# Thirteen looked-up tables kept resident, gathers paced by lookups, and products in runs of 32 rows: an embedding and interaction kernel on eight cores

## The chip, the cores and the metric

One Trainium2 chip, all eight cores. Each core computes 256 rows of the batch of 2048; there is no traffic between cores. The metric is the device time of the slowest core in microseconds.

## The reference

```python
# 26 tables of 1000, 1250, 12500 or 125000 rows x 128; ids is (2048, 26); dense is (2048, 128)
e = stack([tbl_t[ids[:, t]] for t in range(26)], axis=1)
combined = concatenate([dense[:, None, :], e], axis=1)             # 27 vectors of 128 a row
inter = einsum('bfd,bgd->bfg', combined, combined)[:, iu, ju]      # 351 pairs above the diagonal
h = concatenate([dense, inter, dense], axis=1)                     # 607 columns
h = maximum(h @ W_top1 + b_top1, 0)                                # 512
h = maximum(h @ W_top2 + b_top2, 0)                                # 256
y = h @ W_top3                                                     # 1
```

All of it is in fp32.

## The kernel before

**Two ways to fetch a vector.** Thirteen tables (nine of 1000 rows, "small", and four of 1250, "large") are looked up: the whole table is loaded into `tab`, its rows spread over 128 partitions in 8 or 10 parts, and TensorE multiplies each part with a matrix of ones and zeros (`onehot`) of 256 columns, so that the sum over the parts is the table's vector for each of the 256 rows. The other 13 tables are gathered: GpSimd issues 26 indirect DMAs (13 tables, two tiles of 128 rows) into `emb`, and TensorE transposes what they bring, in eight batches of 4, 3, 3, 3, 4, 3, 3, 3 gathers.

**A lookup.** The ids of a pair of tables are spread over the partitions by a matmul (`spread_ids`, L434); ScalarE subtracts each partition's first row (`relative_ids`, L347); VectorE compares with 0 to 7 or 0 to 9 (`one_hots`, L273) for both tables of a pair at once. The first `WHOLE` tables, 0 and 1, are multiplied in whole fp32 (L452), which takes two records a part. The others are split: ScalarE writes a high half (`high_table`, L356), VectorE the rest (`low_table`, L281), and TensorE adds two single-pass matmuls per part (L455, L456). ScalarE then copies the looked-up vectors out of PSUM (`copy_looked_up`, L360). Table 0 is a pair of its own; the others are paired (1, 2), (3, 4) and so on to (11, 12). Three pairs have room in `tab` and in `onehot`, three halves in `tab_hi` and `tab_lo`, and two lookups in PSUM.

**Loads.** SyncE issues in this order: gather ids, looked-up ids, pair 0, pair 1, the dense rows, pairs 2 to 6, the weights. A pair that reuses a place in `tab` waits until the pair three before is done with it (L229, L231). The weights come as one transfer of 128 rows of 22.5 KB. A gather from the seventh on waits for a number of lookups (`lookups_before`): gather 6 for the first, the last gather for the thirteenth.

**The order on each engine is written out by hand.** TensorE: four spreads, the transposes of the dense rows (L551), three spreads, then lookups with a batch of transposes after each two or so (`transposes`, L470). VectorE copies batches 1, 3, 5 and 7 of the transposed vectors out of PSUM (L287), between its one-hot rows and low halves; ScalarE copies batches 0, 2, 4 and 6 (L365). VectorE zeroes `zpair` ahead of its first one-hot rows.

**Products and layers.** `vec` holds the 27 vectors of each of the 256 rows. `row_products` (L477) multiplies them, row by row, 26 by 26, two records a row; four rounds of 64 rows fill one PSUM bank each. ScalarE and VectorE each copy half of a round into `zpair` (L370, L292). Layer 1 adds the dense part (`layer1_dense`, L483) and seven steps of products for each of four blocks of 128 outputs and each of the two tiles (`layer1_pair`, L488, two records each). The dense blocks stand between the products of rounds 0 and 1; 14 of tile 0's 28 layer-1 steps stand one by one between the products of round 3, four rows after each:

```python
for g in range(HALF):
    row_products(3, g)
    if g < 2 * STEPS:
        layer1_pair(0, g // STEPS, g % STEPS)
```

The other 14 and tile 1's 28 follow, then layer 2 (L534) and layer 3 (L541, L543).

Of the kernel before, what the change touches and what calls it, by code (L numbers as in the profile page):

```python
# [10 lines left out]
I32 = mybir.dt.int32  # L11
# [3 lines left out]
P = 128  # L15
# [23 lines left out]
PAIRS = [(0, 1)] + [(j, j + 2) for j in range(1, NH, 2)]  # L39
PAIR_BUFFERS = 3  # L40

WHOLE = 2
# [19 lines left out]

AT_ONCE = 6
# [7 lines left out]

W2_AT = (2 + STEPS) * H1
SMALL_AT = W2_AT + N1 * H2
W_COLS = SMALL_AT + N1 + 2 * N2

# [5 lines left out]
def pair_of(j):  # L81
    return next(u for u, (a, b) in enumerate(PAIRS) if a <= j < b)

# [19 lines left out]
def build(nc, dense, ids, hot_ids, small_tables, large_tables, tables, weights, y):  # L103
    ctx = ExitStack()
    with ctx:
# [9 lines left out]
        idx = sb("idx", [P, len(GATHERS)], I32)  # L115
# [7 lines left out]
        tab = sb("tab", [P, PAIR_BUFFERS, 2, LARGE_PARTS * DIM])  # L123
# [3 lines left out]
        dense_rows = sb("dense_rows", [P, TILES, DIM])  # L127
        emb = sb("emb", [P, len(GATHERS), DIM])
        vec = sb("vec", [P, ROWS_CORE, VECS])
        zpair = sb("zpair", [P, TILES, STEPS, QUADS, GROUPS])  # L130
        ws = sb("ws", [P, W_COLS])


        dense_t = dense_rows[:, :, :].rearrange("d i (s t) -> d i s t", s=QUADS)
        h1 = tab[:, 0, 0, 0:N1 * ROWS_CORE].rearrange("p (n b) -> p n b", n=N1)
        h2 = tab[:, 1, 0, 0:N2 * ROWS_CORE].rearrange("p (n b) -> p n b", n=N2)
        ys = tab[0:1, 2, 0, 0:ROWS_CORE]
# [3 lines left out]
        w2s = ws[:, W2_AT:SMALL_AT].rearrange("p (n h) -> p n h", n=N1)  # L141
        b1s = ws[:, SMALL_AT:SMALL_AT + N1]
        b2s = ws[:, SMALL_AT + N1:SMALL_AT + N1 + N2]
        w3s = ws[:, SMALL_AT + N1 + N2:W_COLS]

# [9 lines left out]
        ids_in = sem("ids_in")  # L155
        hot_ids_in = sem("hot_ids_in")
        pair_in = [sem(f"pair{u}_in") for u in range(len(PAIRS))]
        dense_in = sem("dense_in")
# [34 lines left out]
        def table(j):  # L193
            u = pair_of(j)
            return tab[:, u % PAIR_BUFFERS, j - PAIRS[u][0], 0:parts_of(j) * DIM]

# [10 lines left out]
        def copied_batches(bank, upto):  # L207

            return sum(k % 2 == bank for k in range(upto + 1))
# [11 lines left out]
        def _(sp):  # L221
            def load_pair(u):
                a, b = PAIRS[u]
                if u >= PAIR_BUFFERS:

                    c = PAIRS[u - PAIR_BUFFERS][1]
                    sp.wait_ge(looked_up, min(c, WHOLE))
                    if c > WHOLE:
                        sp.wait_ge(lo_set, c - WHOLE)  # L229
                from_tables = small_tables[:, a:b, :] if b <= NS else large_tables[:, a - NS:b - NS, :]  # L230
                sp.dma_start(tab[:, u % PAIR_BUFFERS, 0:b - a, 0:parts_of(a) * DIM],  # L231
                             from_tables).then_inc(pair_in[u], 16)
# [14 lines left out]
        def _(pool):  # L247
# [7 lines left out]
            pool.wait_ge(ids_in, 16)  # L255
# [9 lines left out]
        def _(dve):  # L265
# [362 lines left out]
```

## Time and profile before

| | us |
|---|---|
| median of 3 runs | 108.73 (107.39 to 109.67) |
| the profiled execution | 104.98 |
| its slowest core, 7: first to last instruction | 103.2 |
| its fastest core, 1 | 93.4 |
| busy on core 7: TensorE matmuls, VectorE, ScalarE, GpSimd | 80.2, 50.1, 38.9, 31.8 |
| moved by DMA, core 7 | 12.22 MB |

The profile is of one execution. Busy times are sums over an engine's instructions on core 7. A row of the chain of waits says when a piece began, how long it lasted and what it was: work on an engine, a transfer waited for, or "issue", time in which nothing that the profile shows was waited for. A matmul in fp32 appears as two records. A row of a timeline has the start, the length, the engine, the line, the operation with its output and inputs, how often it stands there in a row, and in brackets the idle time ahead of it and what ended it.

### The profile page before, as it was taken

What the parts mean: (1) busy time and instruction counts of PE and PEld (TensorE: products, weight loads), DVE (VectorE), ACT (ScalarE), POOL (GpSimd) and SP (SyncE); (2) the same over time, 40 slices, a digit from 0 to 9 for tenths busy, and PEclk for the clock granted to TensorE, in tenths of its full rate; (3) what the DMA queues carried; (4) which work ended last, traced back from release to release, by engine and by line L of the source; (5) the groups of instructions that cost most, each with busy time, mean ns of one, the idle gap of its engine ahead of it and who ended that gap; (6) DMA issues with size and microseconds to landing.
All of it is one profiled execution on the core that took longest, in us unless ns stands there. A gap on an engine that the chain in (4) does not pass through costs nothing.

```text
span 103.2 us, 2143 instructions; the slowest of 8 cores (93.4 to 103.2 us)
## 1 busy us (share of the span) xinstructions
PE 80.2 (78%) x917; PEld 69.3 (67%) x917; DVE 50.1 (49%) x115; ACT 38.9 (38%) x74; POOL 31.8 (31%) x34
## 2 busy tenths in 40 slices
PE   0240079999994299992879988975999999999992
PEld 0320067788993399991779975655676679999950
DVE  0399100944069995899996700786500017001111
ACT  5080049042979008686157241745500016011010
POOL 3779800033747206786533860000000000000000
PEclk9999999999999755999999999999555555699999
DMA  1899960018799969999920011000000000000000
GB/s 10 118 289 270 302 229 13 0 11 302 199 281 275 329 174 274 361 290 385 393 92 6 25 51 32 3 6 0 6 6 0 0 0 0 6 0 0 0 0 0
DMA packets 2949, 12.22 MB, mean 118 GB/s; under 512 B 718, under 2 KB 988, under 8 KB 2556
## 3 DMA queue, kind: packets, MB, share of 16 engines
q1 hardware_dynamic: 2108, 10.39, 32.7%
q0 software_dynamic: 832, 1.71, 5.7%
q8 instruction: 7, 0.11, 0.4%
q14 instruction: 2, 0.02, 0.1%
HBM read 12.09 MB, written 0.00 MB: 117 GB/s over the span
## 4 chain that ended last, share of the span: by engine, by line
PE 67%; DMA 20%; DVE 4%; issue 4%; SPq 2%; ACT 1%
PE h_ps L488 21%; DMA dense_rows<-in_dense 11%; PE hot_ps L452 9%; DMA emb<-in_tbl,idx 9%; PE hot_ps L455 9%; PE hot_ps L456 8%; PE tr_ps L477 5%; PE hot_ps L477 3%; PE hot_ps L534 3%; PE tr_ps L470 3%; DVE onehot L273 3%; PE h_ps L483 2%; PE h_ps L434 2%; DVE tab_lo L281 1%; SPq L231 1%
## 5 line engine op out<-in xcount | busy, mean ns | idle before, releaser
L260 POOL DMA_INDIRECT emb<-in_tbl,idx x26 | 30.9, 1189 | 29.5 <-PE hot_ps L456 13.1
L455 PE MATMUL hot_ps<-onehot,tab_hi 128*128 128x256 f32 x96 | 26.4, 309 | 5.4 <-DVE tab_lo L281 5.3
L456 PE MATMUL hot_ps<-onehot,tab_lo 128*128 128x256 f32 x96 | 25.4, 299 | 0.0
L455 PEld LDWEIGHTS hot_ps<-onehot,tab_hi 128*128 128x128 f32 x96 | 20.1, 209 | 5.9 <-issue 3.8
L488 PE MATMUL h_ps<-zpair,ws 128*128 128x128 f32 x112 | 22.6, 356 | 0.0
L281 DVE TENSOR_TENSOR tab_lo<-tab,tab_hi 128x1024 fp32r<-128x1024 f32 (+1 forms) x11 | 14.4, 1325 | 13.8 <-ACT tab_hi L356 13.8
L273 DVE TENSOR_SCALAR onehot<-hot_rel 128x512 fp32r<-128x512 f32 (+1 forms) x60 | 20.3, 409 | 0.0
L456 PEld LDWEIGHTS hot_ps<-onehot,tab_lo 128*128 128x128 f32 x96 | 20.1, 210 | 0.0
L488 PEld LDWEIGHTS h_ps<-zpair,ws 128*128 128x128 f32 x112 | 18.4, 246 | 0.8
L360 ACT ACTIVATE vec<-hot_ps 128x256 f32<-128x256 f32 x13 | 9.0, 692 | 21.1 <-PE hot_ps L456 14.4
L356 ACT ACTIVATE tab_hi<-tab 128x1024 fp32r<-128x1024 f32 (+1 forms) x11 | 12.8, 1166 | 0.0
L292 DVE COPY zpair<-tr_ps 26x112 f32<-26x112 f32 (+1 forms) x16 | 4.3, 266 | 12.2 <-PE tr_ps L477 12.0
L452 PE MATMUL hot_ps<-onehot,tab 128*128 128x256 f32 x32 | 9.8, 478 | 0.0
L452 PEld LDWEIGHTS hot_ps<-onehot,tab 128*128 128x128 f32 x32 | 7.8, 248 | 1.8 <-issue 0.2
L370 ACT ACTIVATE zpair<-tr_ps 26x112 f32<-26x112 f32 (+1 forms) x16 | 3.9, 247 | 12.5 <-PE tr_ps L477 12.3
L292 DVE COPY zpair<-hot_ps 26x112 f32<-26x112 f32 (+1 forms) x16 | 4.3, 266 | 6.8 <-PE hot_ps L477 6.6
L477 PEld LDWEIGHTS tr_ps<-vec 128*26 128x26 f32 x256 | 4.0, 116 | 4.9 <-issue 4.7
L477 PE MATMUL tr_ps<-vec 128*26 128x26 f32 x256 | 5.9, 209 | 1.7 <-issue 1.7
L434 PE MATMUL h_ps<-hot_ids_r,picks 13*128 13x256 f32 x13 | 3.5, 434 | 4.4 <-DVE hot_ids_r L303 4.4
L551 PE MATMUL tr_ps<-ident,dense_rows 128*128 128x128 f32 x2 | 0.7, 448 | 7.3 <-DMA dense_rows<-in_dense 7.3
L434 PEld LDWEIGHTS h_ps<-hot_ids_r,picks 13*128 13x128 f32 x13 | 2.9, 320 | 4.7 <-issue 4.7
L370 ACT ACTIVATE zpair<-hot_ps 26x112 f32<-26x112 f32 (+1 forms) x16 | 3.9, 247 | 4.2 <-PE hot_ps L477 4.0
(36 smaller groups left out, 48.5 us busy)
## 6 DMA issues: line engine op xcount, KB each, us to landing
tab<-in_small_tables SPq DMA_DIRECT2D x4, 1024.0 KB, 11.6
ws<-in_weights SPq DMA_DIRECT2D x1, 2820.0 KB
tab<-in_large_tables SPq DMA_DIRECT2D x2, 1280.0 KB, 8.5
tab<-in_small_tables SPq DMA_DIRECT2D x1, 512.0 KB
emb<-in_tbl,idx POOLq DMA_INDIRECT x26, 7.6
dense_rows<-in_dense SPq DMA_DIRECT2D x1, 128.0 KB, 10.9
idx<-in_ids SPq DMA_DIRECT2D x1, 13.0 KB, 1.7
hot_ids_i<-in_hot_ids SPq DMA_DIRECT2D x1, 13.0 KB
```

The source lines that it names most:

```text
L260: nc.gpsimd.indirect_dma_start(emb[:, m, :], None, tables[GATHERS[m][1]], bass.IndirectOffsetOnAxis(idx[:, m:m + 1], 0)).then_inc(emb_in[k ...
L273: last = nc.vector.tensor_scalar(onehot[:, u % PAIR_BUFFERS, k, 0:b - a, :], hot_rel[:, a:b, :], float(k), None, ALU.is_equal)
L281: nc.vector.tensor_tensor(tab_lo[:, n, cols], table(j), tab_hi[:, n, cols], ALU.subtract).then_inc(lo_set, 1)
L292: last = nc.vector.tensor_copy(out, from_ps)
L356: nc.scalar.activation(tab_hi[:, n, cols], table(j), ACT.Copy).then_inc(hi_set, 1)
L360: nc.scalar.activation(vec[:, :, j], hot_ps[j % 2][:, 0:ROWS_CORE], ACT.Copy).then_inc(hot_copied, 1)
L434: last = nc.tensor.matmul(h1_ps[u % N1][:, (j - a) * ROWS_CORE:(j - a + 1) * ROWS_CORE], picks[:, j:j + 1].broadcast_to([NH, P]), hot_ids_ ...
L452: last = nc.tensor.matmul(out, table(j)[:, cols], one.bitcast(F32), start=(k == 0), stop=(k == parts - 1))
L455: nc.tensor.matmul(out, tab_hi[:, n, cols], one, start=(k == 0), stop=False)
L456: last = nc.tensor.matmul(out, tab_lo[:, n, cols], one, start=False, stop=(k == parts - 1))
L477: last = nc.tensor.matmul(gram_ps[r][s * SLOT:s * SLOT + OTHER, g * OTHER:(g + 1) * OTHER], row[:, 0:OTHER], row[:, 1:VECS], start=True, s ...
L488: last = nc.tensor.matmul(h1_ps[n][:, i * P:(i + 1) * P], w1p[:, t, n * P:(n + 1) * P], zpair[:, i, t, :, :], start=False, stop=done)
```

## The change

**Loads.** All thirteen looked-up tables get room of their own in `tab`, and SyncE issues them with no wait in six transfers (1, 2, 3, 3, 2 and 2 tables). The looked-up ids go first; second comes one transfer, `own`, of 1148 bytes a partition, with the dense rows, the gather ids, the biases and the last layer's weights. The other weights come as pieces of 2 KB. In DRAM each table is one block.

**Lookups.** Only table 0 is looked up in whole fp32 (`WHOLE = 1`). `onehot` has room for two pairs instead of three, and `zpair` takes the memory of `hot_rel`, so it is zeroed after the last lookup's relative ids are used. The spreads and relative ids of the later pairs move between the first lookups. A batch of transposes stands one lookup later or so. ScalarE copies all batches but number 5 (counted from 0) out of PSUM; before it was every other one. GpSimd's waits are as before, but for the ids, which are now in `own`.

**Products.** Batch 6 is transposed after round 0, batch 7 after round 1, followed by the four dense blocks together. Then come runs of 32 rows of products (rounds 2 and 3) and, between them, tile 0's layer-1 steps in four runs of seven.

```diff
-PAIRS = [(0, 1)] + [(j, j + 2) for j in range(1, NH, 2)]
-PAIR_BUFFERS = 3
-
-WHOLE = 2
+LOADS = [(0, 1), (1, 3), (3, 6), (6, NS), (NS, NS + 2), (NS + 2, NH)]
+PAIRS = [(0, 1)] + [(j, min(j + 2, NH)) for j in range(1, NH, 2)]
+PAIR_BUFFERS = 2
+
+WHOLE = 1
 PART_BUFFERS = 3
...
+DVE_BATCHES = (5,)
...
-        tab = sb("tab", [P, PAIR_BUFFERS, 2, LARGE_PARTS * DIM])
+        tab = sb("tab", [P, table_at(NH)])
...
+        zpair = (hot_rel[:, :, :].rearrange("p j b -> p (j b)")[:, 0:TILES * STEPS * P]
+                 .rearrange("p (i t s g) -> p i t s g", i=TILES, t=STEPS, s=QUADS))
...
-            sp.dma_start(idx[:, :], ids).then_inc(ids_in, 16)
             sp.dma_start(hot_ids_i[:, :], hot_ids).then_inc(hot_ids_in, 16)
-            load_pair(0)
-            load_pair(1)
-            sp.dma_start(dense_rows[:, :, :], dense.rearrange("(i p) d -> p i d", p=P)).then_inc(dense_in, 16)
-            for u in range(2, len(PAIRS)):
-                load_pair(u)
-            sp.dma_start(ws[:, :], weights).then_inc(weights_in, 16)
+            sp.dma_start(own[:, :], own_rows).then_inc(own_in, 16)
+            for u, (a, b) in enumerate(LOADS):
+                from_tables = small_tables[a:b] if b <= NS else large_tables[a - NS:b - NS]
+                sp.dma_start(tab[:, table_at(a):table_at(b)].rearrange("p (j c) -> p j c", j=b - a),
+                             from_tables.rearrange("j p c -> p j c")).then_inc(tables_in[u], 16)
+            sp.dma_start(ws[:, :].rearrange("p (c n) -> p c n", n=BANK),
+                         weights.rearrange("c p n -> p c n")).then_inc(weights_in, 16)
...
-            pool.wait_ge(ids_in, 16)
+            pool.wait_ge(own_in, 16)
...
-            nc.vector.memset(zpair[:, :, :, :, :], 0.0).then_inc(zpair_zeroed, 1)
             one_hots(0)
             one_hots(1)
+            low_table(1)
             low_table(2)
             one_hots(2)
             low_table(3)
             low_table(4)
-            copy_vectors(1)
             one_hots(3)
...
             one_hots(5)
-            copy_vectors(3)
             low_table(9)
             low_table(10)
             one_hots(6)
             low_table(11)
+            low_table(12)
             copy_vectors(5)
-            low_table(12)
             dve.wait_ge(weights_in, 16)
             nc.vector.tensor_tensor(w1d, w1d, ws[:, H1:2 * H1], ALU.add).then_inc(w1_added, 1)
+            nc.vector.memset(zpair, 0.0).then_inc(zpair_zeroed, 1)
             dve.wait_ge(zpair_zeroed, 1)
-            copy_products(0)
-            copy_vectors(7)
-            copy_products(1)
-            copy_products(2)
-            copy_products(3)
+            for r in range(len(ROUNDS)):
+                copy_products(r)
...
             copy_looked_up(12)
             copy_vectors(6)
             act.wait_ge(zpair_zeroed, 1)
-            act.wait_ge(weights_in, 16)
-            for r in range(len(ROUNDS)):
-                copy_products(r)
+            copy_products(0)
+            copy_products(1)
+            copy_vectors(7)
+            copy_products(2)
+            copy_products(3)
...
+            spread_ids(0)
+            spread_ids(1)
+            dense_transposes()
+            spread_ids(2)
+            spread_ids(3)
             look_up(0)
+            spread_ids(4)
             look_up(1)
+            spread_ids(5)
+            look_up(2)
             transposes(0)
-            look_up(2)
             look_up(3)
+            look_up(4)
             transposes(1)
-            look_up(4)
+            spread_ids(6)
             look_up(5)
+            look_up(6)
             transposes(2)
-            look_up(6)
             look_up(7)
+            look_up(8)
             transposes(3)
-            look_up(8)
             look_up(9)
+            look_up(10)
             transposes(4)
-            look_up(10)
-            transposes(5)
             look_up(11)
             look_up(12)
+            transposes(5)
...
+            half_products(0, 0)
+            half_products(0, 1)
             transposes(6)
-            tile0_products()
-            tile1_products()
-            for n in range(2, N1):
-                layer1_pairs(0, n)
+            half_products(1, 0)
+            half_products(1, 1)
+            transposes(7)
+            pe.wait_ge(w1_added, 1)
+            pe.wait_ge(rel_set, len(PAIRS))
+            for n in range(N1):
+                layer1_dense(n)
...
+            half_products(2, 0)
+            pe.wait_ge(gram_copied_act, 2)
+            pe.wait_ge(gram_copied_dve, 2)
+            layer1_pairs(0, 0)
+            half_products(2, 1)
+            layer1_pairs(0, 1)
+            half_products(3, 0)
+            layer1_pairs(0, 2)
+            half_products(3, 1)
+            layer1_pairs(0, 3)
```

ScalarE's order, in which its further copies stand:

```python
relative_ids(0); relative_ids(1); relative_ids(2); relative_ids(3)
high_table(1); high_table(2); copy_dense(); relative_ids(4)
copy_looked_up(0); high_table(3); copy_looked_up(1); high_table(4); copy_looked_up(2)
high_table(5); relative_ids(5); copy_vectors(0); copy_looked_up(3); high_table(6)
copy_looked_up(4); high_table(7); copy_vectors(1); copy_looked_up(5); high_table(8)
relative_ids(6); copy_looked_up(6); high_table(9); copy_vectors(2); copy_looked_up(7)
high_table(10); copy_looked_up(8); high_table(11); copy_vectors(3); copy_looked_up(9)
high_table(12); copy_looked_up(10); copy_vectors(4); copy_looked_up(11); copy_looked_up(12)
copy_vectors(6)
```

## Rows read from the trace of the kernel before

**Rows 1.** The list of cores: span and mean granted clock.

```profile
core 4: 95.3 us, clock 0.964
...
core 7: 103.2 us, clock 0.883
```

**Rows 2.** The chain of waits, core 7: start us, us, what.

```profile
2.58 10.93 DMA dense_rows<-in_dense
...
15.83 9.69 PE hot_ps L452 x32
...
26.07 0.12 PE hot_ps L456
...
37.40 0.21 PE hot_ps L455
...
42.75 9.26 DMA emb<-in_tbl,idx
```

**Rows 3.** Timeline of VectorE, core 7: start us, us, line, operation, count.

```profile
4.56 1.55 DVE L304 MEMSET zpair<- 128x1792 f32 x1 [0.32 <-issue]
...
33.99 2.35 DVE L281 TENSOR_TENSOR tab_lo<-tab,tab_hi 128x1024 fp32r<-128x1024 f32 x2
36.26 2.77 DVE L273 TENSOR_SCALAR onehot<-hot_rel 128x512 fp32r<-128x512 f32 x8
...
42.75 3.59 DVE L273 TENSOR_SCALAR onehot<-hot_rel 128x512 fp32r<-128x512 f32 x10
...
46.99 2.89 DVE L281 TENSOR_TENSOR tab_lo<-tab,tab_hi 128x1280 fp32r<-128x1280 f32 x2
```

**Rows 4.** Timeline of ScalarE, core 7.

```profile
22.10 0.69 ACT L360 ACTIVATE vec<-hot_ps 128x256 f32<-128x256 f32 x1 [4.29 <-PE hot_ps L452]
22.55 1.09 ACT L356 ACTIVATE tab_hi<-tab 128x1024 fp32r<-128x1024 f32 x1
...
39.78 0.94 ACT L365 ACTIVATE vec<-tr_ps 128x384 f32<-128x384 f32 x1
```

**Rows 5.** The chain of waits of core 4, from 60 us.

```profile
61.01 0.55 PE hot_ps L477 x40
...
69.85 0.85 PE tr_ps L477 x57
...
78.52 0.42 PE h_ps L488 x2
...
79.18 9.57 PE h_ps L488 x84
88.75 3.04 PE hot_ps L534 x14
```

**Rows 6.** Timeline of ScalarE, core 4, from 79 us.

```profile
79.26 2.06 ACT L370 ACTIVATE zpair<-tr_ps 26x112 f32<-26x112 f32 x8 [6.55 <-PE tr_ps L477]
```

**Rows 7.** Timelines of GpSimd and then VectorE, core 6.

```profile
30.51 1.09 POOL L260 DMA_INDIRECT emb<-in_tbl,idx  x1 [0.30 <-issue]
...
42.83 8.00 POOL L260 DMA_INDIRECT emb<-in_tbl,idx  x1 [0.30 <-issue]
...
48.53 1.49 DVE L281 TENSOR_TENSOR tab_lo<-tab,tab_hi 128x1280 fp32r<-128x1280 f32 x1
```

**Rows 8.** Landings: core 0 weights, table 0; core 7 pair 1; core 0 gathers.

```profile
ws<-in_weights SPq DMA_DIRECT2D x1, 2820.0 KB, 18.8
...
tab<-in_small_tables SPq DMA_DIRECT2D x1, 512.0 KB, 4.9
...
DMA to landing us min/median/max: 9.4/9.4/9.4
...
DMA to landing us min/median/max: 2.5/7.5/10.9
```

**Rows 9.** Timeline of TensorE, core 7, with the idle time ahead.

```profile
35.35 0.55 PE L455 MATMUL hot_ps<-onehot,tab_hi 128*128 128x256 f32 x1 [3.34 <-DVE tab_lo L281]
```

**Rows 10.** The page of core 7: rate of the transfers in 40 slices.

```profile
GB/s 10 118 289 270 302 229 13 0 11 302 199 281 275 329 174 274 361 290 385 393 92 6 25 51 32 3 6 0 6 6 0 0 0 0 6 0 0 0 0 0
```

More of the change, by code:

```diff
@@ L100, in pair_rows, with build @@
     return rows
-def build(nc, dense, ids, hot_ids, small_tables, large_tables, tables, weights, y):
+def build(nc, own_rows, hot_ids, small_tables, large_tables, tables, weights, y):
     ctx = ExitStack()
@@ L113, in sem @@
             return ctx.enter_context(nc.semaphore(name))
-        idx = sb("idx", [P, len(GATHERS)], I32)
+        own = sb("own", [P, OWN_COLS])
         hot_ids_i = sb("hot_ids_i", [NH, ROWS_CORE], I32)
@@ L153, in build @@
         y_ps = gram_ps[N2][0:1, 0:ROWS_CORE]
-        ids_in = sem("ids_in")
+        own_in = sem("own_in")
         hot_ids_in = sem("hot_ids_in")
-        pair_in = [sem(f"pair{u}_in") for u in range(len(PAIRS))]
-        dense_in = sem("dense_in")
+        tables_in = [sem(f"tables{u}_in") for u in range(len(LOADS))]
         emb_in = [sem(f"emb{k}_in") for k in range(NB)]
@@ L436, in spread_ids, with dense_transposes @@
                 last.then_inc(spread, 1)
+            def dense_transposes():
+                pe.wait_ge(own_in, 16)
+                for i in range(TILES):
+                    last = nc.tensor.transpose(tr_ps[0][:, i * P:(i + 1) * P], dense_rows[:, i, :], ident[:, :])
+                last.then_inc(dense_tr_ready, 1)
             def look_up(j):
@@ L480, in row_products, with half_products @@
                     last.then_inc(gram_ready, 1)
+            def half_products(r, part):
+                for g in range(part * HALF // 2, (part + 1) * HALF // 2):
+                    row_products(r, g)
             def layer1_dense(n):
-                nc.tensor.matmul(h1_ps[n][:, 0:ROWS_CORE], w1d[:, n * P:(n + 1) * P], dense_t[:, :, :, :],
+                nc.tensor.matmul(h1_ps[n][:, 0:ROWS_CORE], w1d[:, n * P:(n + 1) * P], dense_t,
                                  start=True, stop=False)
-            def layer1_pair(i, n, t):
-                done = i == TILES - 1 and t == STEPS - 1
-                last = nc.tensor.matmul(h1_ps[n][:, i * P:(i + 1) * P], w1p[:, t, n * P:(n + 1) * P],
-                                        zpair[:, i, t, :, :], start=False, stop=done)
-                if done:
-                    last.then_inc(h1_ready, 1)
@@ L520, in layer1_pairs @@
-            def layer1_pairs(i, n):
-                if i == 1:
-                    pe.wait_ge(gram_copied_act, 4)
-                    pe.wait_ge(gram_copied_dve, 4)
-                for t in range(STEPS):
-                    layer1_pair(i, n, t)
+            def layer1_pairs(i, n):
+                for t in range(STEPS):
+                    last = nc.tensor.matmul(h1_ps[n][:, i * P:(i + 1) * P], w1p[:, t, n * P:(n + 1) * P],
+                                            zpair[:, i, t, :, :], start=False, stop=(i == TILES - 1 and t == STEPS - 1))
+                if i == TILES - 1:
+                    last.then_inc(h1_ready, 1)
@@ L610 @@
         ids = arr["ids"][rows]
+        gather_ids = np.stack([ids[i * P:(i + 1) * P, GATHERED[g]] for i, g in GATHERS], axis=1)
         own = {
-            "dense": arr["r_dense_features"][rows],
-            "ids": np.stack([ids[i * P:(i + 1) * P, GATHERED[g]] for i, g in GATHERS], axis=1),
+            "own": np.concatenate([*arr["r_dense_features"][rows].reshape(TILES, P, DIM),
+                                   np.ascontiguousarray(gather_ids).view(w1.dtype), smalls], axis=1),
             "hot_ids": ids[:, HOT].T,
@@ L621 @@
     y = nc.dram_tensor("y", (ROWS_CORE, 1), F32, kind="ExternalOutput").ap()
-    build(nc, ap["dense"], ap["ids"], ap["hot_ids"], ap["small_tables"], ap["large_tables"],
+    build(nc, ap["own"], ap["hot_ids"], ap["small_tables"], ap["large_tables"],
           [ap[f"tbl_{t}"] for t in GATHERED], ap["weights"], y)
```

135 lines of the change are left out of this document (57 added, 78 removed).

## The prediction

> **What bounds the kernel now.** The list of cores comes first: the profiled execution took 104.98 us, its slowest core (7) spans 103.2 and core 4, whose clock stayed up longest, 95.3 [rows 1]. So 1.8 us lie outside the span, and the median of the runs (108.73) stands for a slowest core 108.73 - 1.8 - 95.3 = 11.6 us behind an undisturbed one. I work the sum on core 4 and add that excess afterwards.
>
> Then the chain of waits. Its first large piece is no computation: TensorE stands until the dense rows land at 13.5 us, though they are needed only for two transposes; the transfer is fifth in SyncE's queue, behind three tables. Behind it come two lookups in whole fp32, 9.69 us together. From there a small table is 16 matmul records of 0.12 us, 1.95 us in all, and a large one 20 records, 2.4; the same records cost 0.21 at the half rate (1.2 GHz). Later TensorE stands for a gather of 9.26 us [rows 2]. VectorE's timeline gives the second limit: one-hot rows of a small pair 2.77 us and its two low halves 2.35; of a large pair 3.59 and 2.89 [rows 3]. That is 5.1 us a small pair against TensorE's 3.9 plus some 0.5 of transposes. So the lookup stage is VectorE's, plus gaps: it waits there for ScalarE's high halves, and for TensorE's transposes, whose PSUM it copies in order between one-hot rows. Behind the lookups the bound is TensorE alone, with steps that alternate one layer-1 block and four products [rows 5].
>
> **The change part by part.**
>
> *Start.* The dense rows, the gather ids and the small constants come as one transfer of 147 KB, second in the queue, so the 7.3 us stand ahead of the transposes goes. What is late next is table 0. It landed 4.9 us after its issue on core 0 [rows 8], at 6.6; with 130 KB more ahead I take 7.3. Its whole-fp32 lookup is 16 records of the shape of layer 2's, which take 3.04 us at the full clock [rows 5] and would take 6.1 at half of it; the two of before averaged 4.85. TensorE having stood before it, I take 6.0, so it ends at 13.3. The id of the first gather now waits for the 147 KB: some 2 us later than the 2.8 of before; 18 us still lie between it and its transposes, so nothing. Table 1 loses its whole-fp32 lookup (4.85 - 1.95 = 2.9 us of TensorE saved) and needs a high and a low half instead. Tables 1 and 2 landed 9.4 us after an issue at 2.1 [rows 8]; with the extra bytes 12.1. One high half is 1.09 [rows 4], hand-offs 0.3: VectorE starts the low half of table 1 at 13.5.
>
> *Lookups.* From there VectorE has 8 small low halves (4 x 2.35 = 9.4), 4 large (2 x 2.89 = 5.8), three small one-hot pairs (8.3) and two large (7.2): 30.7 us, ending at 44.2 [rows 3]. Its zeroing of 1.55 and its copies of gathered vectors have left this stretch. Two pair buffers instead of three make the one-hot rows of a pair wait for the pair two before; TensorE is ahead of that point by the work of one pair (5.1 against 4.4 us), so I put it at nothing; if TensorE falls to 0.21 a record, its pair takes 6.8 + 0.6 and the wait costs 2.3 us a pair. ScalarE takes over the copies: per small pair two high halves of 1.09, two looked-up copies of 0.69 that overlap their neighbours a little, one vector copy of 0.94, and in some pairs a set of relative ids of about that length: 4.5 to 5.2 us [rows 4] against VectorE's 5.1. Lookup 11 starts at 42.7 with its low half, lookup 12 ends 4.8 later at 47.5; the copy (0.69) and 0.8 of hand-offs put the first products at **49.0**, against 61.01 on core 4 [rows 5]: 12 us.
>
> *Transfers.* Tables no longer wait for a buffer. Core 0 moved the large tables, the weights and 13 gathers, 6.35 MB, between 28.5 and 54.3 us (its weights landed 18.8 us after issue at 35.5 [rows 8]): 0.246 MB per us. Other stretches ran at 0.28. Own rows, tables and gathers, 8.5 MB, then end between 33 and 38 us, where VectorE wants the last table at 41.7; 3.4 MB more with the weights end at 46 to 52. They are wanted at 50.2, and late weights would hold VectorE's zeroing and the first copies: 0 to 1.8 us, I take 0. No row shows 2 KB pieces; the nearest are 4 KB table pieces, beside which a gather lands in 7.5 us (the median; 2.5 on an empty queue, 10.9 at most [rows 8]); beside the long weight rows it took 9.26 [rows 2]. So the pieces are worth between -1 (eleven pieces for one row cost more to move) and +1.8 us for each gather that TensorE waits for, and a clean core waits for none: a batch is issued some 10 us ahead of its transposes.
>
> *Tail.* Products of 64 rows take about 1.6 us. Round 0 ends at 50.6, batch 6 is transposed by 51.1, and ScalarE then has a copy of 0.94, two sets of products at 2.06 [rows 6] and batch 7 at 0.94: 57.3 before tile 1's products may start. Before, VectorE did that last copy between its two sets; this makes TensorE wait 1.8 us behind the dense blocks, which end at 55.5. The zeroing (ready at 51.8) costs VectorE's first copies 1.1, inside the same wait. Then the interleaving: before, a step was 0.42 + 0.18 = 0.60 us, though two block records alone are 2 x 9.57 / 84 = 0.23 and eight of products 0.10 [rows 5], so each of 14 changeovers cost 0.28. Now there are four: 14 x 0.28 - 4 x 0.28 = 2.8 us saved. From 57.3: four runs of products 3.0, four runs of seven blocks 6.4, changeovers 1.1, last copies 0.4 behind them, the 56 records of tile 1 6.4, layer 2 3.04, and 3.5 to the end: **81.2 us** for a clean core, against 95.3. The tail is 32.2 instead of 34.3.
>
> **The excess of the slowest core.** Here sits the one new danger. VectorE will run from about 25 to 44 us without a pause, and without the PSUM copies that used to break it. On core 6 a gather started at 42.83 beside such a stretch and lasted 8.00 us instead of 0.94; it ended 0.8 us after VectorE's last low half (48.53 + 1.49) [rows 7]. Another of the same core began at 30.51, also beside one-hot rows, and took 1.09, so it is a matter of chance. In the new order such a gather, say number 14 given out near 27, would hold until 44.2; two more of its batch need 1.24 each, and landing on a nearly empty queue 2.5 [rows 8]: TensorE resumes at 50.5 with two lookups open and ends them at 56.1, 8.6 us late. After so long a stand it would run at the lower level for a while, as core 7 did from 35.4 to 41.6 with records of 0.21 after it had stood 3.3 us for a low half [rows 2, 9]: half of 6.2 is 3.1. Together 11.7, about the 11.6 that the slowest core of a run lies behind now. 81.2 + 11.7 + 1.8 = **94.7 us**.
>
> The Trainium skill ("SBUF — State Buffer", section "SBUF: two separate sides", the box on the "DVE blocks DMA" trap) says that while VectorE runs an operation that uses the port it shares with GpSimd, GpSimd "cannot write the descriptors" of its own DMAs, and that the loser of that lock is blocked fully. The gather of 8.00 us agrees with that rule, the one of 1.09 does not. Taken strictly it speaks against this change: several batches would starve on every core, the way of the second and the fourth rival, whose sums stand there from rows.
>
> **The rivals.**
> 1. *No gather is starved on any core* (ScalarE, as loaded as VectorE, leaves it small pauses). The excess is then clock alone, say one or two stretches of 3.1: 86 to 91, **89**. Chance 0.28.
> 2. *Starving in two batches*: another 8.6, **103.3**. For it the strict reading and the unbroken stretch; against it that a stalled TensorE stops VectorE too and so frees the next gathers. Chance 0.13.
> 3. *The loads set the pace and nothing is won before the products.* If all transfers in one queue moved only at the pace of before, the last table would land where its last was used, the first products stay at 61, and only the tail's 2.1 is gained: **106.6**. Against it: the DMA engines stood nearly idle from 15 to 23 us, slices 7 to 9 [rows 10]. Chance 0.08; "does not do what it says" is the same case.
> 4. *Slower*: TensorE stalls once for each of batches 1 to 4 because its gathers start inside VectorE's stretch every time. With a stall of 8.6 each, 81.2 + 1.8 + 4 x 8.6 + 3.1 is **120.5**; it decides from the third stall on (83.0 + 25.8 + 3.1 = 111.9). For it: nine of the gathers 10 to 24 start from a wait, inside the stretch. Against: as in rival 2. Chance 0.07.
>
> **How the numbers follow.** My forecast has 0.44, its own range 92 to 98. The range of 88 to 104 takes in most of rival 1 and rival 2, and the bounds of the weights (1.8) and of the pieces. A change of under 2% (106.6 to 110.9) is what a measurement here cannot tell from none. Faster by over 2%: 0.44 + 0.28 + 0.13 + 0.02 of rival 3, which lies on the bound, = 0.87. Within 2%: 0.06. Slower: 0.07.
>
> **What would show it.** Right: the dense transposes near 6 us; the first fp32 lookup from about 7.3; VectorE busy almost without pause from 14 to 44; first products near 49 on clean cores and a span near 81; 84 block records replaced by runs of 14 at 0.23 a pair; on the slowest core a gather of many us on GpSimd. Wrong: high halves that start only when a table lands (loads set the pace), VectorE idle behind ScalarE, the half clock through the lookups (0.21 a record where a clean core has 0.12), or TensorE idle at several transposes.

## The result, and the profile after

The changed kernel takes **83.96 us** (median of 10 runs, 82.68 to 89.1) where the kernel before takes 108.12 (10 runs, 105.78 to 109.67): a ratio of **0.784** (95% interval 0.774 to 0.793). The ratio, here and below, compares only executions in which no half of the chip lagged behind at a lower clock and none ran long, so it isn't the quotient of the two medians. I had forecast 94.7, with a range of 88 to 104. The direction was right, the time was not: the result lies below the range, and below the first rival's 86 to 91.

The profiled execution took 82.57 us. The list of cores, which answers to [rows 1]:

```profile
core 0: 79.8 us, clock 1.000
...
core 5: 80.8 us, clock 1.000
core 6: 80.4 us, clock 1.000
core 7: 80.3 us, clock 0.999
```

All eight lie within 1.0 us, at the full clock; before they lay 9.8 apart. The chain of waits of core 5 (start us, us, what), which answers to [rows 2] and [rows 5]:

```profile
2.58 14.35 DMA tab<-in_small_tables
...
47.93 0.68 ACT vec L357
48.61 0.04 issue
48.65 0.57 PE hot_ps L491 x41
...
51.70 1.75 issue
...
57.19 0.73 PE tr_ps L491 x51
57.92 1.76 PE h_ps L506 x14
...
67.61 6.49 PE h_ps L506 x56
74.10 3.04 PE hot_ps L518 x14
```

The dense rows are gone from it. No gather is left in it either, where core 7 had 9.26 us. (The transfer `own` carries 1160 bytes a partition, 145.0 KB on the page of after, and not 1148; nothing below hangs on it.) The products start at 48.65 instead of 61.01 [rows 5], and runs of fourteen block records take 1.76 us. VectorE's timeline on the same core, which answers to [rows 3]:

```profile
13.27 2.36 DVE L282 TENSOR_TENSOR tab_lo<-tab,tab_hi 128x1024 fp32r<-128x1024 f32 x2 [4.50 <-ACT tab_hi L353]
...
24.14 2.35 DVE L282 TENSOR_TENSOR tab_lo<-tab,tab_hi 128x1024 fp32r<-128x1024 f32 x2
26.41 2.88 DVE L274 TENSOR_SCALAR onehot<-hot_rel 128x512 fp32r<-128x512 f32 x8
...
37.73 3.58 DVE L274 TENSOR_SCALAR onehot<-hot_rel 128x512 fp32r<-128x512 f32 x10
41.24 2.88 DVE L282 TENSOR_TENSOR tab_lo<-tab,tab_hi 128x1280 fp32r<-128x1280 f32 x2
```

From 21.39 to 44.12 there is no bracket: VectorE is the bound of the lookups and never idle. GpSimd beside it, which answers to [rows 7], and the landings on core 0, to [rows 8]:

```profile
27.92 1.12 POOL L261 DMA_INDIRECT emb<-in_tbl,own  x1 [0.61 <-PE hot_ps L470]
29.30 1.92 POOL L261 DMA_INDIRECT emb<-in_tbl,own  x1 [0.27 <-issue]
```

```profile
DMA to landing us min/median/max: 2.5/6.9/8.5
```

The gather at 27.92 began out of a wait, inside VectorE's unbroken stretch, and took 1.12 us. That is the one I expected to be held for some 17.

### The profile page after: what moved, and what is told of

Same layout as the page of the kernel before. It is cut to its first block, busy times and chain, and to the rows that moved or that the text cites. A ratio compares the mean times of both kernels' runs of the same rounds, so it can differ in the third digit from the quotient of the medians.

```text
span 80.8 us, 2139 instructions; the slowest of 8 cores (79.8 to 80.8 us)
## 1 busy us (share of the span) xinstructions
PE 65.5 (81%) x917; PEld 58.1 (72%) x917; DVE 48.8 (60%) x113; ACT 42.1 (52%) x78; POOL 31.7 (39%) x34
## 4 chain that ended last, share of the span: by engine, by line
PE 33%; DVE 27%; DMA 18%; issue 10%; ACT 7%; SPq 2%
DMA tab<-in_small_tables 18%; DVE onehot L274 16%; PE h_ps L506 15%; DVE tab_lo L282 8%; PE hot_ps L518 4%; PE hot_ps L491 4%; PE tr_ps L491 3%; PE hot_ps L469 3%; PE hot_ps L470 3%; DVE hot_rel L293 3%; ACT hot_rel L373 2%; ACT vec L357 2%; ACT vec L368 1%; ACT tab_hi L353 1%; SPq L239 1%
## 5 line engine op out<-in xcount | busy, mean ns | idle before, releaser
L261 POOL DMA_INDIRECT emb<-in_tbl,own x26 | 30.8, 1186 | 16.6 <-PE hot_ps L470 7.2
L506 PE MATMUL h_ps<-hot_rel,ws 128*128 128x128 f32 x112 | 13.8, 279 | 0.7 <-DVE hot_rel L293 0.7
L506 PEld LDWEIGHTS h_ps<-hot_rel,ws 128*128 128x128 f32 x112 | 12.9, 192 | 1.0 <-ACT hot_rel L373 0.8
L368 ACT ACTIVATE vec<-tr_ps 128x384 f32<-128x384 f32 (+1 forms) x7 | 7.3, 1043 | 2.4 <-PE tr_ps L484 2.4
L293 DVE COPY hot_rel<-tr_ps 26x112 f32<-26x112 f32 (+1 forms) x16 | 4.3, 266 | 6.8 <-PE tr_ps L491 6.7
L466 PE MATMUL hot_ps<-onehot,tab 128*128 128x256 f32 x16 | 6.4, 588 | 1.7 <-DMA tab<-in_small_tables 1.7
L373 ACT ACTIVATE hot_rel<-tr_ps 26x112 f32<-26x112 f32 (+1 forms) x16 | 3.9, 247 | 6.2 <-PE tr_ps L491 6.0
L466 PEld LDWEIGHTS hot_ps<-onehot,tab 128*128 128x128 f32 x16 | 4.9, 315 | 3.1 <-issue 2.0
L344 ACT ACTIVATE hot_rel<-h_ps,minus_row 128x512 f32<-128x512 f32 (+1 forms) x7 | 4.3, 650 | 2.0 <-PE h_ps L442 2.0
L491 PE MATMUL hot_ps<-vec 128*26 128x26 f32 x256 | 2.9, 191 | 2.5 <-issue 2.1
## 6 DMA issues: line engine op xcount, KB each, us to landing
own<-in_own SPq DMA_DIRECT2D x1, 145.0 KB, 2.5
```

The lines of the kernel that those rows point to most:

```text
L261: nc.gpsimd.indirect_dma_start(emb[:, m, :], None, tables[GATHERS[m][1]], bass.IndirectOffsetOnAxis(idx[:, m:m + 1], 0)).then_inc(emb_in[k ...
L293: last = nc.vector.tensor_copy(out, from_ps)
L368: nc.scalar.activation(out, from_ps, ACT.Copy).then_inc(tr_copied_act, 1)
L466: last = nc.tensor.matmul(out, table(j)[:, cols], one.bitcast(F32), start=(k == 0), stop=(k == parts - 1))
L491: last = nc.tensor.matmul(gram_ps[r][s * SLOT:s * SLOT + OTHER, g * OTHER:(g + 1) * OTHER], row[:, 0:OTHER], row[:, 1:VECS], start=True, s ...
L506: last = nc.tensor.matmul(h1_ps[n][:, i * P:(i + 1) * P], w1p[:, t, n * P:(n + 1) * P], zpair[:, i, t, :, :], start=False, stop=(i == TILE ...
```

## The experiments

Each ran beside the kernel before on one chip; "spans" are those of its cores, from first to last instruction. The kernel before itself took 105.82 to 108.19 us on these chips (medians), so a difference of 1 or 2 us is read from core spans. TensorE "stands" while it is idle, and a gather is "held" when its instruction lasts over 5 us on GpSimd where the others take about 1. The first four undo one part of the change each.

**Loads paced as before.** Tables come in pair-sized transfers, each waiting for the pair three before, into the same resident places.

```diff
-LOADS = [(0, 1), (1, 3), (3, 6), (6, NS), (NS, NS + 2), (NS + 2, NH)]
+LOADS = PAIRS
+                if u == 3:
+                    sp.wait_ge(looked_up, 1)
+                elif u > 3:
+                    sp.wait_ge(lo_set, PAIRS[u - 3][1] - WHOLE)
```

> The changed kernel with one part undone: the tables come in seven pair-sized transfers, and from the fourth on each waits, as before, until the pair three before is done with (first lookup, then two, four and six low halves). Theory A (the slowest core of before lay 12 us behind an undisturbed one because TensorE's long stands drop its clock, and the changed kernel has no stand above 2 us): the late loads put stands of 2 to 4 us back between lookups, some cores show the lower level, and the time is 88 to 93 us against 84. Theory B (the loads' pace was no limit, since VectorE's 30.7 us of one-hot rows and low halves set the stage): within 1 us of the changed kernel.

Measured: 84.04 us (83.37 to 84.42), ratio 0.780 (0.766 to 0.793). Theory B holds: loads without waits are worth nothing by themselves. On four cores a gather was held for 5.34 us here. They span 80.2 to 81.9 and the other four 78.7 to 79.2, but TensorE stood for a gather on none.

**The dense transposes late again.**

```diff
                 pe.wait_ge(own_in, 16)
+                pe.wait_ge(tables_in[1], 16)
```

> The changed kernel, but the dense transposes, in TensorE's order ahead of the last early spreads and the first lookup, wait for tables 1 and 2 too, which land near 12 us. It puts the old 7 us stand back and moves no transfer. Theory A: the first lookup starts at 12 instead of 7.4, is done near 18.5 instead of 13.7, and every later step is 4.5 to 5 us late: 88.5 us. Theory B (VectorE's chain sets the stage from 13.3 us on and the first lookup is hidden beside it): 1 to 2 us, 85.5.

Measured: 86.80 (86.05 to 87.53), ratio 0.803 (0.792 to 0.814), 2.8 us above the changed kernel and between the two theories. TensorE's timeline of core 5:

```profile
11.01 0.66 PE L450 MATMUL tr_ps<-ident,own 128*128 128x128 f32 x2 [7.21 <-DMA tab<-in_small_tables]
```

A stand of 7.21 us, like the one that opens the chain of before [rows 2], costs 2.8 when it is put back: part of it is hidden beside VectorE's chain.

**Single steps in the tail.**

```diff
+            for g in range(HALF):
+                row_products(3, g)
+                if g < 2 * STEPS:
+                    layer1_step(0, g // STEPS, g % STEPS)
```

> The changed kernel with the old order in the last two rounds: round 2 in one run, then the 14 layer-1 steps one by one between the rows of round 3, then the other 14 steps. My price of 0.28 us a changeover says 10 more changeovers cost 2.8 us: 86.8. Rival (the changeovers are hidden by the copies that TensorE waits for): under 1 us.

Measured: 85.60 (85.39 to 90.9), ratio 0.794 (0.786 to 0.802). The medians differ by 1.6 us; the cores of its profiled execution span 81.9 to 84.0 against 79.8 to 80.8, some 2.6 more. I had 2.8. The step of 0.60 us is back, with no gap between its parts (chain of core 7):

```profile
62.87 0.42 PE h_ps L505 x2
63.28 0.18 PE tr_ps L491 x8
63.47 0.42 PE h_ps L505 x2
```

**Weights in rows of 22.5 KB.** In DRAM they stand by partition, and one transfer takes whole rows.

> The changed kernel with the weights in one transfer of 128 rows of 22.5 KB, as before, instead of 2 KB pieces. Theory A (a clean core waits for no gather): within 0.5 us of the changed kernel; gathers given out beside the weights land 9 to 11 us after issue instead of 7 to 8.5. Rival (the pieces are what keeps TensorE from standing for a gather): a stand of 2 us or more at batch 4 or 5 and 2 to 5 us more in time.

Measured: 83.15 (82.12 to 93.68), ratio 0.773 (0.765 to 0.781): the 2 KB pieces bring nothing, as forecast.

**The old order of copies and transposes**, all else as changed. VectorE copies batches 1, 3 and 5 in their old places, and TensorE transposes a lookup earlier.

```diff
-DVE_BATCHES = (5,)
+DVE_BATCHES = (1, 3, 5)
...
             low_table(4)
+            copy_vectors(1)
             one_hots(3)
...
             look_up(1)
             spread_ids(5)
-            look_up(2)
             transposes(0)
+            look_up(2)
             look_up(3)
-            look_up(4)
             transposes(1)
```

> The changed kernel with the old order inside the lookups: VectorE copies batches 1, 3 and 5 of the transposed vectors between its one-hot rows and low halves, and TensorE transposes the batches where it did before. Theory A (the excess of the slowest core of before, 12 us, is made by TensorE's stands of 3 us and more, after which its clock falls; most of them come from VectorE waiting in order for transposes): a stand of about 3 us returns near 30, clocks fall to 0.96 or less on most cores, and the time is 91 to 95. Theory B (order is worth only VectorE's own 2.8 us of copies): 86 to 87 with clocks near 1.0.

Measured: **95.78** (94.96 to 97.15), 11.8 us above the changed kernel. Its core 0, span 93.2: GpSimd, VectorE and TensorE.

```profile
31.22 7.71 POOL L261 DMA_INDIRECT emb<-in_tbl,own  x1 [3.56 <-PE hot_ps L470]
39.23 8.00 POOL L261 DMA_INDIRECT emb<-in_tbl,own  x1 [0.30 <-issue]
```

```profile
38.03 0.90 DVE L288 COPY vec<-tr_ps 128x384 f32<-128x384 f32 x1
...
44.93 1.48 DVE L282 TENSOR_TENSOR tab_lo<-tab,tab_hi 128x1280 fp32r<-128x1280 f32 x1
```

```profile
50.16 1.12 PE L484 MATMUL tr_ps<-ident,emb 128*128 128x128 f32 x4 [5.91 <-DMA emb<-in_tbl,own]
```

The first gather goes on until VectorE's PSUM copy (38.93), the second until 0.8 us behind VectorE's last operation (47.23 against 46.41); then TensorE stands 5.91 us. On core 6 (span 85.4) nothing is held, and TensorE still stands twice for low halves that come late behind VectorE's copies:

```profile
27.71 0.36 PE L469 MATMUL hot_ps<-onehot,tab_hi 128*128 128x256 f32 x1 [2.38 <-DVE tab_lo L282]
40.65 0.36 PE L469 MATMUL hot_ps<-onehot,tab_hi 128*128 128x256 f32 x1 [2.86 <-DVE tab_lo L282]
```

Over its four executions the cores fall in two groups: 15 of 32 span 82.5 to 86.0 and 17 span 90.5 to 95.3. The held gather separates them: in the profiles of this run and of the next two, on all 15 cores with one TensorE stands 5.48 to 6.26 us for a gather later, and on the nine without nowhere over 1.5. In this one the three with it span 90.9 to 93.2, the five without 82.8 to 85.9, 7.5 us apart on average. With even chances for a core, the slowest of eight is nearly always one of the second group. Of 160 core spans of the changed kernel (20 executions) three are above 86: 87.2, 87.3 and 90.8. None of those three was traced.

**The same with two tables in whole fp32 (`WHOLE = 2`).**

> The same, and table 1 looked up in whole fp32 again. By the rows of before a whole lookup costs 3.0 to 6.1 us against 1.95 of a split one, and the low half it spares VectorE is 1.2. Theory A: 2 to 4 us on top of the kernel with the old order, about 96. Theory B (the early lookups are hidden beside VectorE's chain): 1 us or less.

Measured: 95.56 (94.58 to 97.06). Table 1's whole-fp32 lookup costs nothing in this order, as theory B has it.

**The old order with the dense transposes late.**

> The same, and the dense transposes wait for tables 1 and 2 as well. Everything that was found to matter is then undone but the tail (single steps, 1.6 us when undone by itself) and the paced loads (nothing by themselves). If the parts explain the change, this is near 106 less 2 to 4: 100 to 104, with clocks as before (0.95). If something else carried the 12 us of excess (the loads' pace together with the rest), it stays under 98.

Measured: 101.55 (98.95 to 103.76), 5.8 us more. Seven of eight cores had the gathers of 7.7 and 8.0 us. The kernel before took 106.61 on this chip, so 5.1 us are left between them.

**Gathers late.** Each gather from the seventh on waits for three lookups more.

```diff
-    return 1 + (gather - AT_ONCE) * (NH - 1) // ...
+    return min(NH, 4 + (gather - AT_ONCE) * (NH - 1) // ...)
```

> The changed kernel with one thing moved: each gather from the seventh on waits for three lookups more (some 7.5 us later), so that a batch has about 3 us instead of 10.5 between its last gather and its transposes. Landing takes 7 to 9 us. It makes by hand what a starved gather would: TensorE stands of 4 to 6 us at batches 1 to 4. Theory A: the sum of the stands, up to 18 us, plus 3 us a core for each stretch at the lower clock: 98 to 108, clocks of 0.90 to 0.95. Rival (VectorE runs ahead during a stand and gives part of it back): 90 to 96, clocks still below 0.98.

Measured: 102.61 (97.97 to 103.15). TensorE stands for a batch (core 5):

```profile
29.87 0.90 PE L484 MATMUL tr_ps<-ident,emb 128*128 128x128 f32 x3 [5.73 <-DMA emb<-in_tbl,own]
```

So the room of some 10 us between giving a gather out and transposing it is needed.

The next two split the order part.

**TensorE's half of the old order**: transposes early, ScalarE copies.

> The changed kernel with TensorE's batches of transposes back in their old places, one lookup earlier (batch 5 two earlier); ScalarE still does the copies. It halves the order part that was worth 11.8 us. Theory A: TensorE's place for the transposes decides, because a gather that is held for 7.7 us then has no slack; gathers of 7.7 to 8.0 us and a TensorE stand of 5 us or more on some cores, 91 to 96 us. Rival B: VectorE, standing in order for the transposes, is what brings TensorE's stands and the lower clock; without its copies nothing waits and the time stays at 84 to 86.

Measured: 83.28 (82.31 to 86.12), ratio 0.787 (0.771 to 0.803), as the changed kernel. Theory B holds and A falls: no core of its 40 is above 84.3, and no gather is held in its profile. On the core of 84.3 TensorE stood 4.04 us for its first batch, whose first gather had taken 4.24.

**VectorE's half**: `DVE_BATCHES = (1, 3, 5)`, each copy behind the two low halves, TensorE in the new order.

> The changed kernel with the transposed batches 1 and 3 copied out of PSUM by VectorE again, each behind the two low halves, while TensorE keeps its new order. Two copies of 0.94 us lengthen VectorE's stretch by 1.9 us. Theory A (TensorE's order decides): 85.5 to 86.5, no stand above 2 us. Rival B (copies on VectorE decide): VectorE waits at both for transposes that stand behind a lookup it has yet to feed, TensorE stands 2.4 us or more at each, clock down to 0.94 to 0.96 on some core, 89 to 95.

Measured: 90.87 (85.54 to 93.55). Six of 48 core spans are 88.2 to 91.7, at least one in four of six executions. So two copies of 0.94 us in VectorE's order bring the slow cores back, though more seldom than the old order does. What makes them slow wasn't traced: the profile is of the fastest execution (85.54), and in it six of eight cores have a held gather, here the 22nd, like this one of core 0:

```profile
40.19 6.11 POOL L261 DMA_INDIRECT emb<-in_tbl,own  x1 [2.23 <-PE hot_ps L470]
```

Those six span 81.2 to 83.7, and TensorE stands for a gather on none: a held gather makes a core slow only where its batch is wanted before it lands.

**Every waiting gather shifted by 0.1 us**, to see whether one phase against VectorE's operations decides.

```diff
                         pool.wait_ge(looked_up, lookups_before(m))
+                        nc.gpsimd.memset(scratch[:, m:m + 1], 0.0)
```

> The changed kernel with one tiny memset on GpSimd between the wait and the issue of each gather from the seventh on, which moves the gather's start by about 0.1 us against VectorE's operations. Theory: a gather is held only if it starts at one phase of VectorE's operation (so far 0.15 to 0.18 us after an operation's start), so gathers that start near 0.05 to 0.08 would now be held for 7.7 us; if so the time shows whether the new order has the slack for it: 84 to 85 if it has (10 us between issue and transposes), 90 to 95 if it has not. Rival: no phase matters, no gather in the lookups above 2 us, 84.

Measured: 84.37 (83.63 to 86.01). In its profile no gather was held, though five began 0.15 to 0.18 us behind the start of an operation; in the run above gathers were held that began 0.27 to 0.29 behind one. The theory of one phase falls. What the held gathers share is something else. In each program the one held out of a wait is the same on every core that has one: the 15th in the old order (15 cores of three profiles), the 22nd with paced loads (four) and with VectorE's copies (six).

**Gathers free.** Gathers from the seventh on wait for the first lookup alone, in the old order, in the new one, and in the better version (below).

```diff
-AT_ONCE = 6
+AT_ONCE = 26
```

> The old order of copies and transposes (95.8 us, 11.8 above the changed kernel), with one difference: gathers 7 to 25 wait only for the first lookup, so GpSimd issues them back to back. In all profiles so far no gather that followed another directly beside one-hot rows was held (0 of 496), while 28 of 278 that began after a wait were. So it takes away most of the holding and leaves VectorE's waits for transposes. Theory A (the held gathers of 7.7 and 8.0 us are most of the 11.8): no gather above 2.5 us between 20 and 45 us, no stand of 5 us, 86 to 89 us. Rival B (VectorE standing for the transposes, with TensorE stands of 2.4 and 2.8 us and the half clock behind them, is most of it): 92 to 96.

> The changed kernel with gathers 7 to 25 waiting only for the first lookup, the base for the run above. Theory: the pacing by lookups bought nothing here; the gathers' 1.6 MB arrive among the tables, which wait for nothing: 83 to 85. Rival: they delay the tables of the first lookups, the first low half starts later than 13.3, 85.5 to 88.

> The better version (tail_filled, whose cores spanned 77.0 to 78.4, but whose times reached 94.3 in one run with core 0 at 92.5) with gathers free. Theory: its slow executions are held gathers, so it now stays at 80 to 82 in every run. Rival: they are something else, or free gathers delay the first tables; 83 to 85 or one run above 90.

Measured: 105.61 (104.21 to 106.57), **103.23** (100.75 to 105.08) and 101.94 (94.99 to 102.75). Not what any theory said. In the second, cores 0 to 3 span 79.3 to 81.6 in every execution and cores 5 to 7 mostly 91 to 103. On core 6 ScalarE and VectorE stand:

```profile
40.73 0.68 ACT L357 ACTIVATE vec<-hot_ps 128x256 f32<-128x256 f32 x1 [18.23 <-remote]
```

```profile
40.80 2.78 DVE L274 TENSOR_SCALAR onehot<-hot_rel 128x512 fp32r<-128x512 f32 x8 [17.04 <-remote]
```

The lookup that ScalarE copies here had ended at 18.2; nothing of this core that the trace knows kept it back ("remote"), and ScalarE went on as the core's transfers ended (the rate fell in the slice of 40 to 42.5 us). All eight cores move the same bytes, and four are untouched. I take it that something these engines fetch was behind the gathers and tables; the page lists a queue "instruction" with 7 packets in every kernel here. That is argued, not shown. Shown is that giving gathers out by lookups, which the change kept, is worth some 19 us to this kernel.

The first of the three still answers its question on cores 0 to 3, where no such stand occurs: over its six executions they span 82.5 to 88.0, median 84.6, against 80.1 in the new order, and the traced one has nothing held. The 15 faster cores of the old order have a median of 84.7. So VectorE's waits, with TensorE's stands and the lower clock behind them, cost some 4.5 us a core. The held gathers are the other 7 of the 11.8, as the 7.5 between the two groups has it.

**A better version.** VectorE zeroes ahead of its copy of batch 5 and takes batch 7; runs of 64 rows in rounds 2 and 3; weights in long rows.

```diff
-DVE_BATCHES = (5,)
+DVE_BATCHES = (5, 7)
...
             half_products(1, 0)
-            half_products(1, 1)
             transposes(7)
+            half_products(1, 1)
...
             half_products(2, 0)
+            half_products(2, 1)
             pe.wait_ge(gram_copied_act, 2)
             layer1_pairs(0, 0)
-            half_products(2, 1)
             layer1_pairs(0, 1)
             half_products(3, 0)
-            layer1_pairs(0, 2)
             half_products(3, 1)
+            layer1_pairs(0, 2)
             layer1_pairs(0, 3)
```

With the last gather also given out one lookup earlier:

> An attempt at a better version. Zeroing ahead of the copy of batch 5 (VectorE is idle there for 4.1 us, so 1.5 us less ahead of its first product copies); batch 7 transposed ahead of the second half of round 1 and copied by VectorE, which ends it at about 54 instead of 57.2; both halves of round 2 ahead of the first layer-1 run, both of round 3 ahead of the third, so the last copies are hidden (0.67 us); weights in rows of 22.5 KB; the last gather given out one lookup earlier. The stand of 0.91 us behind the dense blocks and the 0.67 ahead of tile 1 go, and the first layer-1 run starts about 0.7 earlier: 81.5 to 82.5. Rival: another wait takes their place (round 1's copies at 56.4, or batch 7's gather landing at 51.6) and 83.5 to 84.5 stands.

Measured: 84.01 (80.15 to 94.31). The cores span 77.0 to 78.4 in the profile, but one execution had a core of 92.5. With the gathers as in the changed kernel, and the changed kernel beside it on the same chip:

> tail_filled with the gathers given out exactly as in the changed kernel (its own run with the last gather one lookup earlier had cores of 77.0 to 78.4 in the profile but times from 80.15 to 94.31). Batch 7's last gather now lands near 51 to 52 and its transposes stand ahead of the second half of round 1, so TensorE may stand 1 us there: cores of 77.5 to 79, 81 to 82.5 us. Theory: the run of 94.31 came from the moved gathers, and none is above 86 here. Rival: any version of this tail has such runs.

> The changed kernel itself beside the run above, on the same chip, for a comparison without the spread between chips: 83 to 84.5 us, cores of 79.5 to 81; the version with the filled tail should be 1.5 to 2.5 us below it.

Measured: **80.70** (80.08 to 85.74), ratio 0.746 (0.739 to 0.752); the changed kernel 84.21 (82.26 to 92.56), ratio 0.767 (0.757 to 0.778). The gain is real, some 2.6 us a core. The theory on the moved gathers isn't borne out: the changed kernel itself had an execution of 92.56. The better one, at 85.74, shows in its trace what a slow execution can be; those of 92.56 and 94.31 weren't traced. Core 5, span 83.9: GpSimd, VectorE, TensorE.

```profile
24.09 7.74 POOL L260 DMA_INDIRECT emb<-in_tbl,own  x1 [4.14 <-PE hot_ps L471]
```

```profile
29.79 2.45 DVE L281 TENSOR_TENSOR tab_lo<-tab,tab_hi 128x1024 fp32r<-128x1024 f32 x2
```

```profile
40.87 0.90 PE L485 MATMUL tr_ps<-ident,emb 128*128 128x128 f32 x3 [5.41 <-DMA emb<-in_tbl,own]
```

That is my starved gather, in the new order: held for 7.74 us until 31.83, which is 0.8 us behind the end of the first of the two low halves (2.45 us for the pair; where its parts overlap, such a pair takes 2.36). A stand of 5.41 follows, and a core 5.9 us behind the 78.0 of its fellows (median).

## Why the prediction was wrong

- **The sum of a clean core held.** First products at 49.0 forecast, 48.65 measured; tile 1's block records 6.4 and 6.49; the low halves from 13.5 and 13.27; their end 44.2 and 44.12; ScalarE's last copy freeing tile 1's products at 57.3 and 57.19; the span 81.2 and 80.8. The parts agree too: nothing for loads' pace and for pieces; nothing for two buffers, as VectorE never waits from 21.39 us on; 2.8 us for the tail where runs show 1.6 to 2.6. One part had luck: the stand of 1.75 us in round 1 was in no sum. It fell into the wait for ScalarE behind the dense blocks, forecast at 1.8, of which 0.91 was left.
- **The failed step is "the excess of the slowest core".** I put 11.7 us there, as a starved gather of 8.6 on the slowest core plus 3.1 at the half clock. In the profile nothing was held, TensorE stood nowhere for more than 2 us once the lookups had begun, and the clock stayed up. The median lies 84.0 - 1.8 - 80.8 = 1.4 us above the profiled slowest core. The mechanism exists, but it is rare here: three of 160 core spans of the changed kernel are above 86, against 17 of 32 above 90 in the old order. The one traced case with the new lookups cost 5.9. (The rows behind the 8.6 also give less: 44.2 or 45.0, two gathers of 1.24 and a landing of 2.5 make 49.2 to 50.0, where I wrote 50.5.)
- **That 11.7 met the 11.6 of before was no support for it.** The starved core of before is 6, which spans 99.3, only 4.0 behind core 4. Core 7, the slowest, has no held gather. Its products start at 61.59, beside 61.01 on core 4, and 7.3 of its 7.9 us come after that, where its granted clock was 0.70 from 78 to 97 us. From its chain, beside the 9.57 of core 4 [rows 5]:

```profile
84.79 11.74 PE h_ps L488 x84
```

- **What is left of the excess is small.** In the changed kernel's second profile core 0 (82.4) has a granted clock of 0.86 from 50 to 62 us, behind a stand of 1.75 in round 1, and its dense blocks take 3.37 us where core 5 of the first profile took 1.89.
- **I read the change backwards.** I wrote that without VectorE's PSUM copies its stretch has no pause and the danger grows. A PSUM copy does let a held gather go (38.93), but with the copies in VectorE's order there is more holding, not less: 11.8 us come back with the old order, 0 with TensorE's half of it. The same copies make VectorE wait, and TensorE with it. Of the 11.8 some 4.5 us fall on every core, so they belong to the gain of the clean core, which the sum had; the 7 of the held gathers are what the order gave back of the excess, and I had carried them over.
- **The first rival named the right case** (nothing starved) and was priced at 89 for two half-rate stretches that no longer had a cause: with VectorE never waiting there was no stand of 3 us left ahead of them [rows 9]. 81.2 + 1.8 would have been 83.0.
- **The strict rule.** The Trainium skill ("SBUF — State Buffer", "SBUF: two separate sides") has GpSimd unable to write its descriptors while VectorE holds the shared port. The gathers of 7.71, 8.00 and 7.74 us that ended at or within 0.9 us of a copy or a break of VectorE agree with it. The 1.09 of before [rows 7] and the 1.12 at 27.92 don't agree with its strict form. Neither do the counts between 20 and 45 us in the 14 profiles that I had before the free gathers: beside one-hot rows none of 481 gathers that followed another directly was long, and 28 of 223 that came out of a wait were (27 held, one of 2.68 us). Beside low halves 16 more were held, for 8.0 us, each right behind a held one. (An expectation above has 0 of 496 and 28 of 278; over which stretch isn't on record.)
- Left open: what decides whether such a gather is held; why VectorE's copies raise the odds; and what no undone part gives back. That is 4 to 8 us of the 24 by medians (11.8, 2.8 to 5.8, and 1.6 to 2.6 make 16 to 20), or 2.5 to 3.5 beside the kernel before on one chip (106.61 - 101.55, less the tail). The low clock of core 7 of before in its tail would be of that kind: over the same 30 us of the tail it is 0.72 there, and no core of a profile with a part undone is under 0.94. Nothing here shows its cause. Three one-hot buffers and the early zeroing weren't tried alone.

## What to carry to other kernels

Before carrying the slowest core's excess over to a changed order, ask which wait of the order makes it: here an engine that waited in order for another's output made the stands, behind which the clock fell. Keep the bound engine free of waits, and give each transfer more room than its hold and its landing take together: 10 us were too few for a hold of 7.74. Judge a rare event over many cores and executions, as the slowest of eight turns even odds for a core into near certainty, and odds of one in fifty into a long tail of executions.

## What the runs showed of the hardware

- A gather held beside VectorE in the lookups lasted 5.34, 6.11, 7.7 or 8.0 us to within 0.05. In the cases followed up it ended with a PSUM copy of VectorE or 0.8 us behind the end of an operation that the next didn't overlap. Shorter ones exist: 3.9 us on three cores of the kernel before, and 3.3 to 4.8 us on all eight near 7 us, beside its first one-hot rows and right behind another gather. Core 4 of before:

```profile
6.77 3.51 POOL L260 DMA_INDIRECT emb<-in_tbl,idx  x1 [0.30 <-issue]
```

- TensorE stood 1.55 to 1.94 us in the middle of round 1's products on every core, with no operand to wait for (1.75 on core 5, above). In the better version it is 0.83 to 1.35, in the same round; core 0:

```profile
51.50 0.25 PE L492 MATMUL hot_ps<-vec 128*26 128x26 f32 x8
52.60 0.66 PE L492 MATMUL hot_ps<-vec 128*26 128x26 f32 x56 [0.85 <-issue]
```

- The Trainium skill ("Runtime: NRT & Kernel Launch", "Instruction fetch mechanics") says that each engine fetches its instructions ahead by a DMA queue of its own. No run here isolates that; that either this stand or the 17 and 18 us of VectorE and ScalarE with free gathers comes from it is a guess.
- Unpaced gathers hurt cores 4 to 7 alone, in each of 18 executions of three kernels; cores 0 to 3 spanned what they do without held gathers (82.5 to 88.0, 79.3 to 81.6 and 76.5 to 78.8).
